# Clearing the rows of maxima in the query stacks: GpSimd memory sets in place of SyncE transfers

### What is the reference?

```python
h1 = _ln(x, n1_g, n1_b)
x = _attn(h1, h1, q1, k1, v1, o1_w, o1_b, heads) + x
h2 = _ln(x, n2_g, n2_b)
x = _attn(h2, context, q2, k2, v2, o2_w, o2_b, heads) + x
h3 = _ln(x, n3_g, n3_b)
a, g = jnp.split(h3 @ ff_w1 + ff_b1, 2, axis=-1)
return a * gelu(g) @ ff_w2 + ff_b2 + x

def _attn(x, ctx, wq, wk, wv, wo, bo, heads):
    sim = jnp.einsum('bhid,bhjd->bhij', q, k) * scale
    a = jax.nn.softmax(sim, axis=-1)
    out = jnp.einsum('bhij,bhjd->bhid', a, v)
    return out.transpose(0, 2, 1, 3).reshape(b, n, heads * dh) @ wo + bo
```

### What does the change do?

The clearing of rows 0 and 64 leaves SyncE's queue in the loop. GpSimd does it with one memory set per row: the self-attention stack of sequence p + 4 at the start of a pass, once the values product of the sequence two before has been made, and the cross stack of `c` at the end of the pass, behind `split_context(f)`. Each clear then adds 16 to the semaphore to which the transfer added 16. The first self-attention stacks (sequences 0 to 3) and the first cross stacks (0 and 1) are still cleared by transfer.

```diff
-def load_own(sp, b, qk1_dram, v1_dram, qs, ks, vs, zeros, landed):
-
-    clear_max(sp, qs, zeros, landed)
+def load_own(sp, b, qk1_dram, v1_dram, qs, ks, vs, landed):
+
...
-                load_own(sp, b, qk1_dram, v1_dram, qs[1][u], ks[1][u], vs[u], zeros, qkv1_landed[u])
+                if b < 4:
+                    clear_max(sp, qs[1][u], zeros, qkv1_landed[u])
+                load_own(sp, b, qk1_dram, v1_dram, qs[1][u], ks[1][u], vs[u], qkv1_landed[u])
...
-                clear_max(sp, qs[2][u], zeros, q2_landed[u])
+                if b < 2:
+                    clear_max(sp, qs[2][u], zeros, q2_landed[u])
...
+            def clear_rows(stack, landed):
+                for r in (0, 64):
+                    row = stack[r:r + 1].rearrange("p a c n -> p (a c n)").bitcast(F32)
+                    link(nc.gpsimd.memset(row, 0.0))
+                pool.sem_inc(landed, 16)
+
+            def clear_own(b):
+                if b is None:
+                    return
+                pool.wait_ge(pv_made, PV_AT[1, b - 2, G - 1] + 1)
+                clear_rows(qs[1][b % 2], qkv1_landed[b % 2])
+
+            def clear_cross(b):
+                e = EXP_AT[2, b - 2, G - 1, 2]
+                pool.wait_ge(exp_full[e % 2], e // 2 + 1)
+                clear_rows(qs[2][b % 2], q2_landed[b % 2])
...
                 second_residual(31)
+                clear_cross(31)
...
+                clear_own(p + 4 if p + 4 < B else None)
                 inverse_deviation(c)
                 first_residual(f)
                 second_residual(c)
                 split_context(f)
+                clear_cross(c)
```

More of the change, by code:

```diff
@@ L1790, in _ @@
                     sp.wait_ge(v_stored[1], 16)
-                    load_own(sp, 1, qk1_dram, v1_dram, qs[1][1], ks[1][1], vs[1], zeros, qkv1_landed[1])
+                    clear_max(sp, qs[1][1], zeros, qkv1_landed[1])
+                    load_own(sp, 1, qk1_dram, v1_dram, qs[1][1], ks[1][1], vs[1], qkv1_landed[1])
                 elif k == NK - 2:
@@ L1806, in _ @@
                     sp.wait_ge(v_stored[0], 16)
-                    load_own(sp, 0, qk1_dram, v1_dram, qs[1][0], ks[1][0], vs[0], zeros, qkv1_landed[0])
+                    clear_max(sp, qs[1][0], zeros, qkv1_landed[0])
+                    load_own(sp, 0, qk1_dram, v1_dram, qs[1][0], ks[1][0], vs[0], qkv1_landed[0])
             sp.wait_ge(landed["o_b"], 32)
```

### Where does the old version spend its time?

How to read it: one execution, slowest core, us unless ns; L and a number is a source line. 1 busy time by engine, 2 the same in 40 slices (tenths; PEclk the granted TensorE clock), 3 DMA queues, 4 the chain that set the end, 5 groups by cost and what they waited for, 6 DMA issues and landing times. The chain is left out here.

```text
span 1352.1 us, 35354 instructions
## 1 busy us (share of the span) xinstructions
PE 1300.3 (96%) x13364; PEld 1206.1 (89%) x13364; DVE 825.6 (61%) x1729; ACT 682.4 (50%) x1558; POOL 382.7 (28%) x545
## 2 busy tenths in 40 slices
PE   6999889999999999999999999999889999999999
PEld 4999778899898889889898898898689999999999
DVE  5554377777777777777777777777664324252521
ACT  5665246565565565565565565565454231313131
POOL 5421212212212212212212212212266233333331
PEclk9999799999999999999999999999999999999999
DMA  4776645445445455445445445443202101010000
GB/s 126 237 251 210 196 130 153 125 135 155 126 132 165 135 148 168 147 146 163 151 127 144 141 124 146 143 126 106 53 24 73 49 2 49 0 48 0 24 1 25
DMA packets 121670, 155.60 MB, mean 115 GB/s; under 512 B 25013, under 2 KB 115373, under 8 KB 121517
## 3 DMA queue, kind: packets, MB, share of 16 engines
q1 hardware_dynamic: 121516, 153.52, 37.4%
HBM read 62.98 MB, written 28.93 MB: 68 GB/s over the span
## 5 line engine op out<-in xcount | busy, mean ns | idle before, releaser
L1396 ACT ACTIVATE probs<-expin 120x400 f32<-120x400 f32 (+2 forms) x635 | 312.2, 505 | 158.9 <-PE expin L751 102.9
L1073 DVE TENSOR_REDUCE neg_max<-score 100x2 f32<-100x722 f32 x320 | 290.2, 907 | 58.5 <-PE score L725 46.2
L751 PE MATMUL expin<-qs,ks 128*120 128x200 f32 (+2 forms) x1270 | 235.3, 276 | 7.1 <-DMA qs<-max_parts 4.8
L751 PEld LDWEIGHTS expin<-qs,ks 128*120 128x120 f32 (+2 forms) x1270 | 191.9, 180 | 26.4 <-DMA qs<-max_parts 9.2
L725 PE MATMUL score<-ks,qs 128*100 128x362 f32 x640 | 165.2, 339 | 6.6 <-DVE neg_max L1073 4.7
L2566 DVE SCALAR_TENSOR_TENSOR hidden<-ps_a,b_cols,gelu 128x320 f32<-128x320 f32 x100 | 55.1, 551 | 163.7 <-PE ps_a L2490 159.2
L1576 POOL TENSOR_TENSOR var_eps<-mv,eps 100x1 f32<-100x1 f32 x32 | 6.1, 190 | 419.4 <-DVE mv L1141 419.4
L2728 POOL TENSOR_TENSOR hid_lo<-hidden,hid_hi 128x320 fp32r<-128x320 f32 x100 | 89.1, 892 | 120.6 <-ACT hid_hi L2636 120.4
L2648 ACT ACTIVATE gelu<-ps_g,b_cols 128x320 f32<-128x320 f32 x100 | 52.8, 528 | 134.4 <-PE ps_g L2490 134.4
L167 DVE TENSOR_REDUCE neg_max<-score 100x10 f32<-100x1000 f32 x62 | 74.4, 1200 | 57.7 <-PE score L160 57.7
L725 PEld LDWEIGHTS score<-ks,qs 128*100 128x100 f32 x640 | 82.9, 166 | 18.0 <-DVE neg_max L1073 6.3
(11 more groups left out here) (219 smaller groups left out, 2975.1 us busy)
## 6 DMA issues: line engine op xcount, KB each, us to landing
ks<-kc_parts SPq DMA_DIRECT2D x192, 181.0 KB, 3.0
qk_dram<-qk_parts SPq DMA_DIRECT2D x32, 500.0 KB, 5.3
qs<-q_parts SPq DMA_DIRECT2D x192, 75.0 KB
ks<-qk_dram SPq DMA_DIRECT2D x96, 125.0 KB
ctx_raw<-in_ctxT SPq DMA_DIRECT2D x64, 180.5 KB
ks<-kc_parts SPq DMA_DIRECT2D x96, 90.5 KB, 2.2
qs<-qk_dram SPq DMA_DIRECT2D x64, 125.0 KB
v_dram<-v_rows SPq DMA_DIRECT2D x32, 132.8 KB
```

What stands on the lines that cost most here:

```text
L751: mm = pe.matmul(dst, ks[a][u][:, c, j0:j0 + n], qs[a][u][:, :, q_slot(c) if a == 2 else c, :], start=True, stop=True)
L1073: ins = nc.vector.tensor_reduce(dst, src, AX_X, ALU.max, negate=True)
L1396: nc.scalar.activation(probs[e % NPT][0:n, :], expin[e % 2][0:n, 0:HG * N], ACT.Exp, scale=SCALE)\
```

### How long did it take before?

| | us |
|---|---|
| Time, median of 3 runs | 1356.31 (1354.94 to 1356.92) |
| Profiled execution, its own time | 1353.86 |
| Span of the profile | 1352.1 |
| TensorE matmul busy | 1300.3 (96%) |
| TensorE weight load busy | 1206.1 (89%) |
| VectorE busy | 825.6 (61%) |
| ScalarE busy | 682.4 (50%) |
| GpSimd busy | 382.7 (28%) |

### What did the forecast say?

TensorE was taken as the bottleneck of the middle stretch, a pass lasting about 25.8 us. A longer wait, 0.55 x 28 = 15 us, less some absorption, gave 12 us net: 1368 us, range 1351 to 1378.

### What happened to the run time?

Run time went up by 1.1%.

The kernel after took 1369.26 us (median of 4 runs, 1367.78 to 1371.45) against 1355.62 us for the kernel before, taken alongside: a ratio of 1.0107, 95% interval 1.0081 to 1.0132, so 13.6 us slower. The span of the profile went from 1352.1 to 1366.0 us.

The account below looks back on a forecast made before the run.

Parts of the forecast that it names:

- A memory set on one row costs as much as one on 128: GpSimd stack clears: one partition assumed to cost as much as 128, 2.105 us for 2,400 elements, 1.764 for 2,000.
- The own-stack clear is free: GpSimd's clear of the self-attention stack, 3.5 us, falls into its idle time ahead of the deviation and costs nothing.
- The cross clear becomes a wait and recurs each pass: Queued behind the context split, it ends near 729.45 us; cross scores begin at about 729.6 instead of 729.28, every pass.
- The size of the wait: TensorE ahead of the cross scores: a new wait of 0.8 to 0.9 us replaces one that averaged 0.3.
- The wait that was replaced: TensorE's cross exponent waiting for the stored maxima: 9.2 us in 18 waits, about 0.3 us a pass, gain up to 9.
- The share that is absorbed: Where TensorE already waits for VectorE or ScalarE, some of the 15 us is absorbed, leaving 12 us net.
- The other way: One-row memset clearly under 1.7 us: clear done before 728.8, no new wait, gain some 7 us, about 1349; faster 0.18.

### Why was the prediction right?

**The main cause.** The cross-stack clear on GpSimd is queued behind the context split and ends after TensorE could begin the cross scores. In the trace after, the clear ends at 738.73 us, the cross scores start at 738.88, and they start 0.93 us behind the exponent ahead of them; with the clear moved ahead of the split that distance is 0.29 us. The delay recurs in every pass of the loop: the passes lasted 25.93 to 26.01 us, with 14.9 us of matmul waits ahead of the cross scores in all, where before they lasted 25.25 to 26.14 us, 25.52 on average. With the clears of the cross stacks alone on GpSimd the kernel took 1367.62 us, with those of the self-attention stacks alone 1355.07, against 1355.78 before. With the order of the clear and the split exchanged, and nothing else, it took 1347.86.

**The total.** 1368 us were forecast, 1369.26 measured (1.0107 times before, interval 1.0081 to 1.0132). The mechanism was right, but that the total came this close is in part luck: the wait, the wait that it replaced and an absorption were all mis-sized, as below.

**A memory set on one row costs as much as one on 128.** This was assumed, and it held: two of one row and 2,400 elements took 4.24 us together, against 2.105 us each on 128 rows. The Trainium skill, in "GPSIMD Engine Reference", section "Instruction dispatch", says that every core of the engine gets the same instruction and works on its own 16 partitions. The trace agrees with what follows from this, that fewer rows do not shorten the instruction: 2.12 us for one row, 2.105 for 128.

**The own-stack clear is free.** It held: the memory sets of the self-attention clear (3.58 us in the trace) fill idle time, and alone they gave a ratio of 0.9996 (0.9980 to 1.0012).

**The cross clear becomes a wait and recurs each pass.** It held. The prediction had the clear end 6.18 us after the second half of the split began, and this repeat each pass because the split waits for TensorE; the clear ended 738.73 - 732.79 = 5.94 us after it, and the cross scores came 6.07 to 6.11 us after it in every pass.

**The size of the wait was too large.** The prediction put 0.8 to 0.9 us in place of 0.3. Measured as a delay of the cross scores, it was 0.93 - 0.29 = 0.64 us. The start without any wait was read rightly, 5.53 us after the second half of the split began, against 725.12 - 719.66 = 5.46 us with the clear ahead of the split. The end of the clear was put 0.24 us too late: 0.2 us had been allowed beside the two memory sets, which took 4.24 us together instead of 2 x 2.105 = 4.21, and the first began at 734.49, 0.06 us before the trace ends the split (732.79 + 1.76).

**The wait that was replaced was priced too high as well.** The prediction put it at 0.3 us a pass, "up to 9 us", from the 9.2 us that TensorE's weight loads waited for the stored maxima. The matmuls waited only 4.8 us for them. The pass that was read, with a wait of 0.51 us, was also one of the long ones: 25.84 us, where the mean was 25.52. What it was worth is seen where it is gone and no new wait stands in its place: with the clear ahead of the split a pass took 25.35 instead of 25.52 us, 0.17 us a pass and 4.5 us over the loop.

**The share that is absorbed did not exist.** The prediction took 0.55 us a pass, 15 us for the loop, and 3 off for slack at VectorE and ScalarE. A pass grew by 0.45 us, which makes 12.2 us over 27 steps. None of the delay was given back: against the passes of 25.35 us without either wait it is 25.97 - 25.35 = 0.62 us, as much as the delay of 0.64 us. Another 1.7 us came on top outside those steps. So the loop alone was overstated by about 3 us, an absorption of 3 us that no row shows offset that, and what the ends of the loop added was left out.

**The other way.** The prediction gave 1349 us for a clear that is done before the cross scores are ready, but only for a memory set that is shorter on one row. That did not come about. The same state, brought about by the other order, took 1347.86 us, which is below the stated range of 1351 to 1378. The whole gain was 7.9 us; beside the 4.5 us of the loop, 3.5 us of the traces' difference lies in the run-out (66.5 us before, 63.0 here), where the clock fell to 0.81 in the trace of before and stayed at 1.00 in this one. With the self-attention clears alone on GpSimd and the cross stacks still cleared by transfer the run-out took 64.1 us with no such fall. So part of the 3.5 us may be the one execution that was traced; how much is open.

**Contention between GpSimd and VectorE** is not seen. The row maxima of the cross scores on VectorE took 907 ns each before and after, and VectorE's busy time went from 825.6 to 822.9 us, although GpSimd's rose by 222 us.

### What carries over to other kernels?

Before moving work to an engine with idle time, ask in which gap of that engine's order it will stand, and what is waiting behind it. The same 4.24 us of memory sets a pass cost 0.45 us a pass behind the context split, and none ahead of it, in a gap of 6.1 us. Price a wait that will go by the idle time of the matmuls (4.8 us here, 4.5 gained in the loop) and not by that of the weight loads (9.2 us), and do not subtract slack that no row shows. When the bottleneck engine comes to wait for a few microseconds, look at its granted clock behind the wait as well.

### What did the runs show of the hardware that was not expected?

A wait can cost more than its length. With a third memory set in each cross clear (one run), TensorE idled 2.65 us ahead of the cross scores in a pass where it idles 0.47 after the change. The granted clock was 0.50 already in the last whole microsecond of this idle time and stayed there for over 6 us (712 to beyond 718 us). A pair of score matmuls took 0.90 us instead of 0.55, and of the 4.75 us that a pass grew only some 2.15 were waiting. In the loop of the kernel after, with the 0.47 us wait, the clock stayed at 1.00. Between the two lies no fixed outcome: a wait of 1.96 us at the end of that kernel's loop was followed by 8 us at a clock of 0.57, and one of 1.95 us at the same place, with the cross clears alone on GpSimd, by 8 us at 1.00. The Trainium skill, in "TensorE: Matmul & The Clock Gate", section "What's actually happening", names the same two levels, 1.2 GHz for an idle engine and 2.4 GHz for a busy one. The trace agrees: the stretches inside the slow part show 0.50, those well outside it 1.00, and the one across its end 0.90.
